# A transformer block on eight cores: loads of the score stacks split by head group, rows of negated maxima on GpSimd's queue

## The chip, the cores and the metric

The kernel runs on the 8 cores of one Trainium2 chip. Each core takes one of eight sequences, does the whole computation for it and shares nothing with the others. The metric is the device time of the slowest core, in microseconds (us). A core has five engines with an instruction stream each: TensorE (PE, matrix products; PEld is its loading of weights), VectorE (DVE), ScalarE (ACT), GpSimd (POOL) and SyncE (SP), which here only issues DMA transfers. They synchronise by semaphores.

## The reference

Per core, x has 1024 tokens of 256 numbers, float32. Cut to what matters:

```python
def _L0_attn_ref(x, W1, b1, W2, b2):
    y = jnp.einsum('bse,ef->bsf', x, W1) + b1
    y = y.reshape(B, S, H, -1).transpose(0, 2, 1, 3)      # 16 heads
    q, k, v = jnp.split(y, 3, axis=-1)                    # 16 numbers per head each
    w = jnp.einsum('bhqd,bhkd->bhqk', q, k) / dk
    w = w * mask - NEG_BIG * (1.0 - mask)                 # causal
    w = jax.nn.softmax(w, axis=-1)
    attn = jnp.einsum('bhqk,bhkd->bhqd', w, v)
    ...
    return jnp.einsum('bse,ef->bsf', attn, W2) + b2

x = x + _layernorm(_L0_attn_ref(_layernorm(x), ...))
x = x + _layernorm(_L0_ffn_ref(_layernorm(x), ...))       # 1 shared and 16 routed experts, the best 8 per token weighted
```

## The kernel before, in words

**Stages.** The first 40 us load and normalise x, transpose it and form the first q and k. Up to about 275 us the attention runs. From there to the end TensorE works through the 17 experts, whose products are written out for both tiles of 512 tokens.

**Numbers in parts.** For accuracy near float32 a number is kept as a high and a low part, and a product is the sum of three (`three_products`, L268, whose matmuls all carry L274). For the scores, the three are stacked along the contraction: `q_stack` (`qs`) holds for a head 16 rows of q high, 16 of q low and 16 of q high, `k_stack` (`ks`) 16 rows of k high, high and low. Two heads lie in one stack of 128 partitions, each in a band of 64. Behind its 48 rows a band of `qs` has two rows with the high and low part of the negated row maximum, and `ks` has ones there, so that one matmul gives score minus maximum.

**How the stacks are filled.** The 16 heads are 4 groups of 4. Group 0 is placed by TensorE itself. q and k of the others are written to DRAM (`store_qk`, L508, 16 transfers) and read back in the new layout by `load_stacks(g0, g1)` (L516): for each band and part two transfers into `qs` (L530, one a tile of 512 queries) and one into `ks` (L527), 18 in all, 16 partitions each. GpSimd sets the constant rows beforehand (`fills`, L481, L610, semaphore `s_fill`). Every landing adds 16 to a semaphore `s_ld`; 18 transfers add `LOADS` = 288.

**Halves and their order.** A half is a group and a tile of 512 queries: `HALVES` = (0,0), (0,1), (1,0), (2,0), (3,0), (1,1), (2,1), (3,1), written n = 0 to 7. For each, TensorE first forms all scores ("first", L1076, L1078), of which VectorE takes row maxima (L853). TensorE transposes these (L1182), VectorE negates and splits them (L874, L876, "negate", semaphore `s_ml`), and four DMAs of 4 KB carry the rows into `qs` (L564, semaphore `s_row`). Then TensorE forms the scores again with the maxima in ("second", L1076, L1078), ScalarE takes the exponential (L985) and TensorE multiplies with v (L1173). ScalarE copies the result of a half (L999), GpSimd gathers its sums by a DMA (L630), VectorE inverts them (L766), GpSimd splits the inverse into three bfloat16 parts (L620, L623), SyncE spreads these by three DMAs (L549), and TensorE (L1096), VectorE (L770), ScalarE (L971) and GpSimd (L634) scale and split the half.

**What sets the order.** `attention_schedule` (L131) writes one list of steps; firsts of one half are mixed with seconds of the one before, and small steps come at written distances. Each engine walks the same list and does its own part of each step, in order, so a wait holds back all that stands behind it on that engine. Seven PSUM banks of 512 columns are handed out in a ring to firsts and seconds; a step waits until the last user of its bank has been read. For halves 0 to 7 there are 15, 20, 60, 45, 46, 25, 41 and 21 steps between "negate" and the first "second" of the half.

SyncE's part in the attention is in this list too: the stores, at n = 0 the rows of maxima and behind them groups 2 and 3 in one load, later rows, parts of inverses and experts' weights (L542). TensorE waits on `s_ld` ahead of the firsts of groups 1, 2 and 3 (L1141).

Of the kernel before, what the change touches and what calls it, by code (L numbers as in the profile page):

```python
# [10 lines left out]
F32 = mybir.dt.float32  # L11
# [9 lines left out]
TILE = 512  # L21
# [4 lines left out]
HG = 4  # L26
# [301 lines left out]
def build(nc, x_in, w1_in, b1c_in, b1v_in, w2_in, gate_in, ebias_in, w_in, ident_in, masks_in,  # L328
# [4 lines left out]
    with ExitStack() as es:  # L333
# [98 lines left out]
        def heads(step, par, c0, c1):  # L432
# [12 lines left out]
        s_ld, s_place, s_placer, s_pl, s_pa, s_pd = (sem(n) for n in (  # L445
            "stacks_loaded", "place_loaded", "place_ready", "placed", "placed_by_scalar", "placed_by_vector"))
# [45 lines left out]
        with nc.Block() as block:  # L492

            @block.sync
            def _(sp):
# [20 lines left out]
                def load_stacks(g0, g1):  # L516

                    sp.wait_ge(s_qkst, STORED[g1 > 2])
                    sp.wait_ge(s_fill, FILLS * (g1 - 1))
                    for which, order in ((0, (0, 1, 0)), (1, (0, 0, 1))):  # L520
                        for par in range(2):
                            for row, part in enumerate(order):
                                src = qk_dram[which, part, g0 * HG * DH:g1 * HG * DH].rearrange(
                                    "(a b d) n -> b d a n", b=2, d=DH)[par]
                                rows = slice(par * BAND + row * DH, par * BAND + (row + 1) * DH)
                                if which:
                                    sp.dma_start(ks[rows, g0 * HG + par:g1 * HG:2].bitcast(F32), src).then_inc(s_ld, 16)  # L527
                                    continue
                                for t in range(NT):
                                    sp.dma_start(qs[rows, t, g0 * PAIRS:g1 * PAIRS].bitcast(F32),  # L530
                                                 src[:, :, t * TILE:(t + 1) * TILE]).then_inc(s_ld, 16)
# [3 lines left out]
                load_stacks(1, 2)  # L535
# [15 lines left out]
                for step in ATTENTION:  # L551
# [4 lines left out]
                    if step.kind == "negate":  # L556

                        n, = step.args
                        g, qh = HALVES[n]
                        sp.wait_ge(s_ml, n + 1)  # L560
                        for par in range(2):
                            for row in range(2):
                                at = par * BAND + ROWS + row
                                sp.dma_start(qs[at:at + 1, qh, g * PAIRS:(g + 1) * PAIRS].bitcast(F32),  # L564
                                             mhl[par * PAIRS * SUB:(par + 1) * PAIRS * SUB, row].bitcast(F32)
                                             ).then_inc(s_row, 16)
                        if n == 0:
                            load_stacks(2, NG)
                        if n == 2:


                            sp.wait_ge(s_set, 5)
                            load_expert(0)
                            sp.wait_ge(s_w2l, 2)
                            load_expert(1)
# [18 lines left out]
            def _(pool):  # L594
# [36 lines left out]

                def low(n):
                    pool.wait_ge(s_ah, n + 1)
                    pool.tensor_tensor(attn(1, *HALVES[n]), on[:, n % 2], attn(0, *HALVES[n]).bitcast(F32),  # L634
                                       ALU.subtract).then_inc(s_al, 1)
# [14 lines left out]
                for step in ATTENTION + EXPERTS:  # L650
                    if step.kind == "low":
                        low(step.args[0])
                    if step.kind == "gather":
                        gather_sums(step.args[0])
                    if step.kind == "parts":
                        split_inverse(step.args[0])
# [361 lines left out]
            def _(pe):  # L1018
# [111 lines left out]
                for step in ATTENTION:  # L1130
# [6 lines left out]
                    if step.kind == "first":  # L1137
                        n, pr, i, part, pars = step.args
                        g, qh = HALVES[n]
                        if g and qh == 0:  # L1140
                            pe.wait_ge(s_ld, LOADS * min(g, 2))  # L1141
# [138 lines left out]
```

## Time and profile before

| | us |
|---|---|
| median of 3 runs (lowest to highest) | 547.19 (547.01 to 547.76) |
| profiled execution, its own time | 547.12 |
| its span on the slowest core, core 4 | 544.2 |
| spans of the eight cores | 541.2 to 544.2 |
| TensorE busy, of the span | 492.4 (90%) |
| VectorE, ScalarE, GpSimd busy | 356.8, 201.4, 176.1 |
| longest wait of TensorE for `k_stack<-qk_scratch`, core 4 | 9.0 |
| the same wait on cores 0 and 2 | 8.3, 9.5 |

The span runs from the first to the last instruction of a core, and the device time holds some 3 us more around it. All rows below are of core 4. "TensorE busy" is modelled from the starts of pipelined matmuls, and neighbours overlap.

### The profile page before, as it was taken

What the parts mean: (1) busy time and instruction counts of PE and PEld (TensorE: products, weight loads), DVE (VectorE), ACT (ScalarE), POOL (GpSimd) and SP (SyncE); (2) the same over time, 40 slices, a digit from 0 to 9 for tenths busy, and PEclk for the clock granted to TensorE, in tenths of its full rate; (3) what the DMA queues carried; (4) which work ended last, traced back from release to release, by engine and by line L of the source; (5) the groups of instructions that cost most, each with busy time, mean ns of one, the idle gap of its engine ahead of it and who ended that gap; (6) DMA issues with size and microseconds to landing.
All of it is one profiled execution on the core that took longest, in us unless ns stands there. A gap on an engine that the chain in (4) does not pass through costs nothing.

```text
span 544.2 us, 7804 instructions; the slowest of 8 cores (541.2 to 544.2 us)
## 1 busy us (share of the span) xinstructions
PE 492.4 (90%) x2940; PEld 391.2 (72%) x2940; DVE 356.8 (66%) x714; ACT 201.4 (37%) x365; POOL 176.1 (32%) x199
## 2 busy tenths in 40 slices
PE   0579984999899989999999999999999999999992
PEld 0459664476676745469878888888888888888881
DVE  1557982458986594445949766656667566676666
ACT  2542131655456367832413232322323223222233
POOL 1997000112211150221304883245532355310002
PEclk9989996999999999999999999999999999999997
DMA  7038893300200010300000311111011110000002
GB/s 178 10 88 168 193 125 46 120 3 4 61 4 3 2 59 4 118 2 1 2 0 2 116 59 59 58 59 59 4 56 59 59 59 0 1 2 0 1 0 77
DMA packets 13916, 26.13 MB, mean 48 GB/s; under 512 B 5388, under 2 KB 8088, under 8 KB 13880
## 3 DMA queue, kind: packets, MB, share of 16 engines
q1 hardware_dynamic: 13192, 24.65, 17.9%
q10 hardware_dynamic: 432, 0.92, 0.7%
q0 software_dynamic: 256, 0.08, 0.4%
q8 instruction: 23, 0.38, 0.3%
q14 instruction: 13, 0.11, 0.1%
HBM read 21.14 MB, written 4.19 MB: 47 GB/s over the span
## 4 chain that ended last, share of the span: by engine, by line
PE 78%; DVE 8%; DMA 6%; ACT 3%; issue 2%; SPq 2%; POOL 1%; ACTq 0%; POOLq 0%
PE banks L274 56%; PE banks L1076 12%; PE banks L1173 6%; DMA k_stack<-qk_scratch 4%; PE banks L1078 2%; DVE max L853 2%; DMA x<-in_x 2%; ACT probs L985 1%; PE banks L1054 1%; SPq L530 1%; PE banks L1026 1%; DVE probs L799 1%; ACT normed L317 1%; DVE norm_x_stats L744 0%; SPq L564 0%
## 5 line engine op out<-in xcount | busy, mean ns | idle before, releaser
L274 PE MATMUL banks<-xT_hi,k_stack 128*128 128x512 f32 x544 | 176.6, 396 | 1.1 <-issue 0.8
L274 PEld LDWEIGHTS banks<-xT_hi,k_stack 128*128 128x128 f32 x544 | 102.3, 188 | 24.7 <-issue 1.7
L853 DVE TENSOR_REDUCE max<-banks 128x1 f32<-128x512 f32 (+3 forms) x160 | 93.6, 626 | 40.2 <-PE banks L1078 29.9
L985 ACT ACTIVATE probs<-banks 128x512 f32<-128x512 f32 (+2 forms) x160 | 82.3, 559 | 85.8 <-PE banks L1078 70.7
L274 PE MATMUL banks<-xT_lo,k_stack 128*128 128x512 f32 x272 | 107.5, 395 | 0.0
L274 PEld LDWEIGHTS banks<-k_stack 128*128 128x128 f32 x816 | 101.9, 190 | 4.3 <-DVE k_stack L783 0.9
L274 PE MATMUL banks<-k_stack 128*128 128x256 f32 x816 | 103.2, 282 | 0.8 <-DVE k_stack L783 0.7
L1007 ACT ACTIVATE probs<-banks 128x512 f32<-128x512 f32 x68 | 40.5, 598 | 162.4 <-PE banks L274 162.3
L777 DVE SCALAR_TENSOR_TENSOR probs<-probs,banks 128x512 f32<-128x512 f32 x68 | 46.7, 687 | 81.8 <-ACT probs L1007 81.7
L643 POOL TENSOR_TENSOR k_stack<-w_stage,one 128x512 fp32r<-128x512 f32 x39 | 44.7, 1146 | 114.1 <-PE banks L274 114.1
L1076 PE MATMUL banks<-k_stack,q_stack 128*128 128x512 f32 (+2 forms) x192 | 68.0, 399 | 11.1 <-DMA k_stack<-qk_scratch 9.0
L1076 PE MATMUL banks<-q_stack,k_stack 128*128 128x512 f32 (+2 forms) x192 | 68.9, 404 | 1.8 <-DVE max L853 1.3
L274 PEld LDWEIGHTS banks<-xT_lo,k_stack 128*128 128x128 f32 x272 | 51.2, 188 | 10.9
L1011 ACT ACTIVATE k_stack<-probs 128x512 fp32r<-128x512 f32 x68 | 42.7, 628 | 35.7 <-DVE probs L779 35.7
L1076 PEld LDWEIGHTS banks<-q_stack,k_stack 128*128 128x128 f32 x192 | 35.8, 192 | 26.8 <-DVE max L853 9.7
L1076 PEld LDWEIGHTS banks<-k_stack,q_stack 128*128 128x128 f32 x192 | 36.2, 192 | 25.9 <-issue 14.1
L799 DVE SCALAR_TENSOR_TENSOR probs<-banks,combine,probs 128x256 f32<-128x256 f32 x128 | 53.0, 475 | 2.4 <-PE banks L274 2.4
L647 POOL TENSOR_TENSOR k_stack<-w_stage,k_stack 128x512 fp32r<-128x512 f32 x39 | 50.7, 1300 | 3.0
L783 DVE TENSOR_TENSOR k_stack<-probs,k_stack 128x512 fp32r<-128x512 f32 x68 | 48.9, 722 | 3.0
L779 DVE SCALAR_TENSOR_TENSOR probs<-probs,banks 128x512 f32<-128x512 f32 x68 | 46.7, 687 | 2.3
L1173 PE MATMUL banks<-probs,v 128*32 128x512 f32 (+3 forms) x384 | 41.0, 500 | 2.8 <-ACT probs L985 2.0
L630 POOL DMA_DIRECT2D sums<-attn_raw x8 | 5.9, 741 | 79.3 <-ACT attn_raw L999 79.3
(117 smaller groups left out, 456.8 us busy)
## 6 DMA issues: line engine op xcount, KB each, us to landing
w_stage<-in_w SPq DMA_DIRECT2D x17, 768.0 KB, 4.4
q_stack<-qk_scratch SPq DMA_DIRECT2D x12, 128.0 KB, 6.9
k_stack<-qk_scratch SPq DMA_DIRECT2D x6, 256.0 KB, 17.1
x<-in_x SPq DMA_DIRECT2D x2, 512.0 KB, 11.1
qk_scratch<-qk_hi SPq DMA_DIRECT2D x4, 256.0 KB, 6.3
qk_scratch<-qk_lo SPq DMA_DIRECT2D x4, 256.0 KB, 6.4
out<-x SPq DMA_DIRECT2D x4, 256.0 KB, 2.3
w_stage<-in_w ACTq DMA_DIRECT2D x1, 768.0 KB, 8.2
```

The source lines that it names most:

```text
L274: last = pe.matmul(out, a(c), b(c), start=(c == 0 and n == 0), stop=(c == chunks - 1 and n == 2))
L643: pool.tensor_tensor(wh[:, r, a].rearrange("p c n -> p (c n)"), es_[w % STAGES][:, a].rearrange("p c n -> p (c n)"), one[:].broadcast_to(( ...
L647: pool.tensor_tensor(wl[:, r, a], es_[w % STAGES][:, a], wh[:, r, a].bitcast(F32), ALU.subtract).then_inc(s_el, 1)
L777: dve.scalar_tensor_tensor(v[:, k], th[:, k], 1.0, ps_g[:, k], ALU.add, ALU.mult).then_inc(s_g, 1)
L779: dve.scalar_tensor_tensor(h[:, r, k], v[:, k], 0.5, ps_u[:, k], ALU.mult, ALU.mult).then_inc(s_h, 1)
L783: dve.tensor_tensor(hl[:, r, k], h[:, r, k], hh[:, r, k].bitcast(F32), ALU.subtract).then_inc(s_hl, 1)
L799: dve.scalar_tensor_tensor(y[:, t, s], ps_y(t)[:, s], combine[:, t, s, w - 1:w], y[:, t, s], ALU.mult, ALU.add).then_inc(s_acc, 1)
L853: dve.tensor_reduce(m[:, par[0]:par[-1] + 1, pr, i % SUB], heads(step, par, 0, seen(n, i, part)), AX.X, ALU.max).then_inc(s_mx, 1)
L985: act.activation(pt[:, key % PROBS, 2 * pr + par[0]:2 * pr + par[-1] + 1, 0:w], heads(step, par, wide - w, wide), ACT.Exp, scale=float(DH) ...
L1011: act.activation(hh[:, n % 2, k], h[:, n % 2, k], ACT.Copy).then_inc(s_hh, 1)
L1076: last = pe.matmul(o, lhs(par), rhs(par), start=True, stop=mask_at is None)
L1173: last = pe.matmul(po[hd * SLOT:(hd + 1) * SLOT, TILE - w:TILE], vs[:, j, col:col + SLOT], pt[:, key % PROBS, hd, 0:w], start=j == 0, stop ...
```

## The change

Two things change. The load of the stacks takes one group at a time, each with a semaphore of its own (`s_ld` becomes a list of three), and groups 2 and 3 are loaded right behind the last store of q and k, each by 18 transfers; before, one set of 18 carried both behind half 0's rows of maxima. And the rows of negated maxima of all eight halves are issued by GpSimd (`place_maxima`) at the same step of the list as before, not by SyncE. The transfer of the first two experts' weights stays at "negate" of half 2 in SyncE's walk, without the wait for that half's maxima.

```diff
-        s_ld, s_place, s_placer, s_pl, s_pa, s_pd = (sem(n) for n in (
-            "stacks_loaded", "place_loaded", "place_ready", "placed", "placed_by_scalar", "placed_by_vector"))
+        s_ld = [sem(f"stacks_loaded{g}") for g in range(1, NG)]
...
-                def load_stacks(g0, g1):
-
-                    sp.wait_ge(s_qkst, STORED[g1 > 2])
-                    sp.wait_ge(s_fill, FILLS * (g1 - 1))
+                def load_stacks(g):
+
+                    sp.wait_ge(s_qkst, STORED[g > 1])
+                    sp.wait_ge(s_fill, FILLS * g)
...
-                                src = qk_dram[which, part, g0 * HG * DH:g1 * HG * DH].rearrange(
+                                src = qk_dram[which, part, g * HG * DH:(g + 1) * HG * DH].rearrange(
...
                     if step.kind == "qk":
                         store_qk(step.args[0])
-                    if step.kind == "negate":
-
-                        n, = step.args
-                        g, qh = HALVES[n]
-                        sp.wait_ge(s_ml, n + 1)
-                        for par in range(2):
-                            for row in range(2):
-                                at = par * BAND + ROWS + row
-                                sp.dma_start(qs[at:at + 1, qh, g * PAIRS:(g + 1) * PAIRS].bitcast(F32),
-                                             mhl[par * PAIRS * SUB:(par + 1) * PAIRS * SUB, row].bitcast(F32)
-                                             ).then_inc(s_row, 16)
-                        if n == 0:
-                            load_stacks(2, NG)
-                        if n == 2:
-
-
-                            sp.wait_ge(s_set, 5)
-                            load_expert(0)
-                            sp.wait_ge(s_w2l, 2)
-                            load_expert(1)
+                        if step.args[0] == len(QK_ORDER) - 1:
+                            load_stacks(2)
+                            load_stacks(3)
+                    if step.kind == "negate" and step.args[0] == 2:
+                        sp.wait_ge(s_set, 5)
+                        load_expert(0)
+                        sp.wait_ge(s_w2l, 2)
+                        load_expert(1)
...
+                def place_maxima(n):
+
+                    g, qh = HALVES[n]
+                    pool.wait_ge(s_ml, n + 1)
+                    for par in range(2):
+                        for row in range(2):
+                            at = par * BAND + ROWS + row
+                            pool.dma_start(qs[at:at + 1, qh, g * PAIRS:(g + 1) * PAIRS].bitcast(F32),
+                                           mhl[par * PAIRS * SUB:(par + 1) * PAIRS * SUB, row].bitcast(F32)
+                                           ).then_inc(s_row, 16)
...
+                    if step.kind == "negate":
+                        place_maxima(step.args[0])
...
                         if g and qh == 0:
-                            pe.wait_ge(s_ld, LOADS * min(g, 2))
+                            pe.wait_ge(s_ld[g - 1], LOADS)
```

SyncE's stream around the last stores, before (a row is a DMA, out<-in, its shape and how many stand in a row; `qk_scratch` is the DRAM copy, `neg_max` the maxima, `w_stage` the experts' weights):

```order
L513 DMA qk_scratch<-qk_hi 128x512
L513 DMA qk_scratch<-qk_lo 128x512
L564 DMA q_stack<-neg_max 1x8x128 x4
L530 DMA q_stack<-qk_scratch 16x4x512 x12
L527 DMA k_stack<-qk_scratch 16x4x1024 x6
L564 DMA q_stack<-neg_max 1x8x128 x8
L542 DMA w_stage<-in_w 128x1536 x2
L549 DMA inverse_by_head<-inverse_parts 4x32x16 x3
```

The same place after the change:

```order
L514 DMA qk_scratch<-qk_hi 128x512
L514 DMA qk_scratch<-qk_lo 128x512
L532 DMA q_stack<-qk_scratch 16x2x512 x12
L528 DMA k_stack<-qk_scratch 16x2x1024 x6
L532 DMA q_stack<-qk_scratch 16x2x512 x12
L528 DMA k_stack<-qk_scratch 16x2x1024 x6
L544 DMA w_stage<-in_w 128x1536 x2
L551 DMA inverse_by_head<-inverse_parts 4x32x16 x6
```

One load of 18 transfers with four heads each has become two of 18 with two heads each (a band holds two heads of a group), directly behind the stores, and the rows of maxima are gone from this queue.

GpSimd's stream from its last fill to half 0's low part, before:

```order
L610 MEMSET q_stack 32x2x1024
L630 DMA sums<-attn_raw 128x1x16
L620 CAST inverse_parts<-inverse 128x16
L623 TENSOR_TENSOR inverse<-inverse,inverse_parts 128x16
L620 CAST inverse_parts<-inverse 128x16
L623 TENSOR_TENSOR inverse<-inverse,inverse_parts 128x16
L620 CAST inverse_parts<-inverse 128x16
L634 TENSOR_TENSOR qk_lo<-attn_raw,qk_hi 128x512
```

And after the change:

```order
L600 MEMSET q_stack 32x2x1024
L629 DMA q_stack<-neg_max 1x8x128 x12
L620 DMA sums<-attn_raw 128x1x16
L610 CAST inverse_parts<-inverse 128x16
L613 TENSOR_TENSOR inverse<-inverse,inverse_parts 128x16
L610 CAST inverse_parts<-inverse 128x16
L613 TENSOR_TENSOR inverse<-inverse,inverse_parts 128x16
L610 CAST inverse_parts<-inverse 128x16
L629 DMA q_stack<-neg_max 1x8x128 x4
L635 TENSOR_TENSOR qk_lo<-attn_raw,qk_hi 128x512
```

Twelve DMAs with the rows of halves 0, 1 and 2 now stand ahead of the gather of half 0's sums, and the four of half 3 ahead of half 0's low part.

## Rows read from the trace of the kernel before

**Rows 1.** Page, the chain that ended last: shares of the span by line.

```profile
PE banks L274 56%; PE banks L1076 12%; PE banks L1173 6%; DMA k_stack<-qk_scratch 4%; PE banks L1078 2%; DVE max L853 2%; DMA x<-in_x 2%; ACT probs L985 1%; PE banks L1054 1%; SPq L530 1%; PE banks L1026 1%; DVE probs L799 1%; ACT normed L317 1%; DVE norm_x_stats L744 0%; SPq L564 0%
```

**Rows 2.** The same chain in order of time: start us, us, what.

```profile
61.56 0.43 SPq L530
...
68.59 19.97 DMA k_stack<-qk_scratch
```

**Rows 3.** Timeline of TensorE: start, us, engine, line, operation, [idle before <-releaser].

```profile
62.09 0.19 PEld L1076 LDWEIGHTS banks<-q_stack,k_stack 128*128 128x128 f32 x1 [0.41 <-DVE max L853]
...
79.47 0.22 PE L1078 MATMUL banks<-mask,ident_r 128*128 128x128 f32 x1
88.70 0.55 PE L1076 MATMUL banks<-k_stack,q_stack 128*128 128x256 f32 x1 [9.01 <-DMA k_stack<-qk_scratch]
...
91.36 0.78 PE L1076 MATMUL banks<-q_stack,k_stack 128*128 128x512 f32 x1
...
107.65 0.38 PE L1096 MATMUL banks<-inverse_by_head,spread 12*128 12x512 bf16 x1
...
109.91 0.36 PE L1076 MATMUL banks<-k_stack,q_stack 128*128 128x256 f32 x1
```

**Rows 4.** Windows: length, busy us (instructions) per engine, granted clock, DMA share, GB/s.

```profile
79.70:88.70 9.00, 0.00 (x1) 0.03 (x1) 0.69 (x1) 0.00 (x0) 0.00 (x0) 0.74 0.81 95
88.70:94.61 5.91, 5.91 (x29) 4.92 (x30) 2.93 (x7) 2.09 (x5) 0.00 (x0) 0.53 0.00 1
...
100.00:140.00 40.00, 39.35 (x287) 27.05 (x287) 26.54 (x49) 22.67 (x46) 7.00 (x19) 1.00 0.17 53
```

**Rows 5.** Timeline of SyncE's queue: the time spent on issuing DMAs.

```profile
38.37 6.42 SPq L530 DMA_DIRECT2D q_stack<-qk_scratch  x12
...
57.75 2.82 SPq L564 DMA_DIRECT2D q_stack<-neg_max  x4
60.67 5.53 SPq L530 DMA_DIRECT2D q_stack<-qk_scratch  x12
...
74.64 22.15 SPq L564 DMA_DIRECT2D q_stack<-neg_max  x8
...
101.55 1.86 SPq L549 DMA_DIRECT2D inverse_by_head<-inverse_parts  x3
```

**Rows 6.** Line L527, loads of k_stack for group 1 alone, 44 to 48 us.

```profile
L527 SPq DMA_DIRECT2D k_stack<-qk_scratch x6: 423/423/424, 44.8 to 47.2; - x6
...
DMA to landing us min/median/max: 3.7/5.1/6.1
```

**Rows 7.** Line L513, the last stores, 52 to 53 us.

```profile
L513 SPq DMA_DIRECT2D qk_scratch<-qk_lo x2: 452/483/514, 51.7 to 52.7; - x2
...
DMA to landing us min/median/max: 6.6/6.6/6.7
```

**Rows 8.** Timeline of GpSimd: last fill, and two gathers of sums.

```profile
50.21 1.81 POOL L610 MEMSET q_stack<- 32x2048 f32 x1
95.17 0.90 POOL L630 DMA_DIRECT2D sums<-attn_raw  x1 [43.16 <-ACT attn_raw L999]
...
218.37 0.78 POOL L630 DMA_DIRECT2D sums<-attn_raw  x1 [5.64 <-ACT attn_raw L999]
```

**Rows 9.** Line L630, all eight gathers: ns min/median/max, and landing.

```profile
L630 POOL DMA_DIRECT2D sums<-attn_raw x8: 691/698/896, 95.2 to 233.5; - x8
...
DMA to landing us min/median/max: 2.1/2.2/4.7
```

**Rows 10.** Timeline of VectorE: maxima of halves 0, 1, 2, and a cast.

```profile
57.44 0.28 DVE L876 SCALAR_TENSOR_TENSOR neg_max<-banks,neg_max 16x128 fp32r<-16x128 f32 x1
...
58.31 13.95 DVE L853 TENSOR_REDUCE max<-banks 128x1 f32<-128x512 f32 x25
...
74.33 0.28 DVE L876 SCALAR_TENSOR_TENSOR neg_max<-banks,neg_max 16x128 fp32r<-16x128 f32 x1
...
93.41 0.28 DVE L876 SCALAR_TENSOR_TENSOR neg_max<-banks,neg_max 16x128 fp32r<-16x128 f32 x1
...
218.79 0.58 DVE L758 CAST k_stack<-w_stage 128x512 fp32r<-128x512 f32 x1
```

More of the change, by code:

```diff
@@ L444, in build @@
         s_qkst = sem("qk_stored")
-        s_ld, s_place, s_placer, s_pl, s_pa, s_pd = (sem(n) for n in (
-            "stacks_loaded", "place_loaded", "place_ready", "placed", "placed_by_scalar", "placed_by_vector"))
+        s_ld = [sem(f"stacks_loaded{g}") for g in range(1, NG)]
+        s_place, s_placer, s_pl, s_pa, s_pd = (sem(n) for n in (
+            "place_loaded", "place_ready", "placed", "placed_by_scalar", "placed_by_vector"))
         s_set = sem("constants_set")
@@ L526, in load_stacks @@
                                 if which:
-                                    sp.dma_start(ks[rows, g0 * HG + par:g1 * HG:2].bitcast(F32), src).then_inc(s_ld, 16)
+                                    sp.dma_start(ks[rows, g * HG + par:(g + 1) * HG:2].bitcast(F32), src
+                                                 ).then_inc(s_ld[g - 1], 16)
                                     continue
                                 for t in range(NT):
-                                    sp.dma_start(qs[rows, t, g0 * PAIRS:g1 * PAIRS].bitcast(F32),
-                                                 src[:, :, t * TILE:(t + 1) * TILE]).then_inc(s_ld, 16)
+                                    sp.dma_start(qs[rows, t, g * PAIRS:(g + 1) * PAIRS].bitcast(F32),
+                                                 src[:, :, t * TILE:(t + 1) * TILE]).then_inc(s_ld[g - 1], 16)
                 for n in range(QK_FIRST):
                     store_qk(n)
-                load_stacks(1, 2)
+                load_stacks(1)
                 sp.wait_ge(s_placer, 1)
```

## The prediction, on record before the result was known

> **What bounds the kernel now.** I read the chain of waits first. Three quarters of the span is TensorE's own work, so only a gap in TensorE's stream is worth anything, and the chain names one: "DMA k_stack<-qk_scratch 4%" [rows 1]. In order of time it shows SyncE's queue issuing a long run of loads from 61.56 us and then a DMA piece of 19.97 us, from the issue of the last load to its landing at 68.59 + 19.97 = 88.56 us [rows 2]. Then TensorE's timeline: after 79.47 + 0.22 = 79.69 us nothing runs until 88.70, with 9.01 us of idle put down to that DMA [rows 3]. The instruction that waits is the first score of half 3, group 2, queue 0. The windows say the rest: in the idle 9.00 us the granted clock is a mean 0.74, in the 5.91 us behind it 0.53 (the lower level, 1.2 of 2.4 GHz, nearly throughout), while TensorE is busy 5.91 of 5.91 us; between 100 and 140 us it is 1.00 with TensorE busy 39.35 of 40 [rows 4]. So the wait costs twice: 9.0 us of nothing and 5.9 us at half speed, in a program that is bound by TensorE afterwards.
>
> Why the load is late: its 18 transfers carry groups 2 and 3 together (3.15 MB: 12 of 128 KB, 6 of 256 KB) and count on one semaphore, so group 2's first score waits for group 3's bytes as well. From the first issue at 60.67 [rows 5] to 88.56 is 27.9 us, some 113 GB/s. Group 1, the same shapes with half the bytes, was issued from 38.37 [rows 5] and its last transfer at 47.2 with a landing of at most 6.1 us [rows 6], so done by 53.3: 14.9 us. The same rate; the load is limited by transfer, and half the bytes take half the time.
>
> **Part 1, loads by group, ahead of the rows of maxima.** SyncE's queue now waits only for the last store before it loads group 2. That store was issued at 52.7 and landed within 6.7 us [rows 7], so at 59.4; GpSimd's fills ended at 50.21 + 1.81 = 52.02 [rows 8] and hold nothing. Group 2 is therefore there at 59.4 + 14.9 = 74.3 us (by half of the old 27.9 us, 73.4). TensorE asks for it at 79.7. The 9.0 us go whole, with 5.4 us to spare. The number of issues rises from 18 to 36; at 0.46 us each (5.53 us for 12 [rows 5]) they end at 59.4 + 36 x 0.46 = 76.0 us, ahead of the transfers, so they cost nothing. Group 3 has all bytes by 59.4 + 27.9 = 87.3 us. TensorE first asks for it in half 4, at 109.91 in the old trace [rows 3], some 11 us earlier in the new one: 98.9, with 11 us to spare. The first experts' weights are queued behind group 3 and used only in the splits of the weights, behind half 4's start; nothing.
>
> The clock: if TensorE doesn't stand, I take the upper level for the stretch that ran at half, 5.91 us at 0.53. It was busy throughout [rows 4], so at full speed it needs 5.91 x 0.53 / 1.00 = 3.1 us; gain 2.8 us. Lower end 0 (the clock stays down for another reason), upper end 2.95.
>
> **Part 2, rows of maxima by GpSimd's queue.** 8 halves x 4 DMAs of 4 KB leave SyncE's queue and enter GpSimd's. The trace has no such DMA on GpSimd, so I bound it. GpSimd's own DMA, the 8 KB gather of sums, keeps it busy 0.69 to 0.90 us and lands 2.1 to 4.7 us after its issue [rows 9]; the 4.7 is the one at 95.17 [rows 8]. Four back to back: at best 4 x 0.69 = 2.8 us until the last is issued; at worst each waits for the one before, 4 x 2.2 = 8.8 us in all. I take 0.8 us each and, where loads run beside, the 4.7 us landing.
>
> Half 0: the maxima are ready at 57.44 + 0.28 = 57.72 [rows 10]. With 0.3 us to start, the fourth DMA starts at 60.4 and lands between 62.5 and 65.1 (serial: 66.8). TensorE's first second score is at 62.09, and what it waited for there was a bank that VectorE had to free, 0.41 us [rows 3]: it runs a ring of seven banks ahead of VectorE. So it can stand for about six reductions before VectorE starves, and these take 13.95 / 25 = 0.56 us each [rows 10]: 3.3 us of cover, against a wait of 0.4 to 3.0 us. I cost it at 0. If the cover goes, it costs what exceeds 3.3 us (serial: 1.4).
>
> Half 1 matters more. The maxima are ready at 74.33 + 0.28 = 74.61 [rows 10]. In the old trace SyncE queued their rows behind the loads at 74.64 [rows 5], and TensorE used them at 91.36, 2.66 us of half-speed work after 88.70 [rows 3]; in the new one it comes there at 79.7 + 1.4 = 81.1. By GpSimd: start 74.9, fourth issue 77.3, landing 79.4 to 82.0 (serial: 83.7). Wait of 0 to 0.9 us (2.6); I take 0.9, since group 3's load runs beside all of it.
>
> Half 2: its four DMAs now stand ahead of the gather of half 0's sums in GpSimd's stream. In the old trace the maxima are ready at 93.41 + 0.28 = 93.69 [rows 10] and the gather issues at 95.17 [rows 8]; in the new one the gather comes about 93.7 + 0.3 + 3.2 = 97.2 on the old scale, 2.0 us later. Behind it wait the inverse, its parts, SyncE's three DMAs at 101.55 [rows 5] and TensorE's spread at 107.65 [rows 3]. SyncE's three issues end at 103.41; with a landing of 2.2 us the old slack is 107.65 - 105.6 = 2.0 us, just used up. I add 0.3 us. Halves 3 to 7 have one group of four DMAs each, and 21 to 46 steps of the schedule between maxima and first use, against 15 for half 0, which I cost at 0; these too.
>
> One rule of the Trainium skill speaks against this part. The trace has a gather of 0.78 us at 218.37 while VectorE ran a cast from SBUF to SBUF at 218.79 [rows 8, 10], against 0.69 at best. The page "SBUF — State Buffer", section "🔬 SBUF: two separate sides", says that VectorE in such a copy locks GpSimd out of the port by which it writes descriptors, and gives about 620 ns alone and 3100 ns overlapped. By that figure four held DMAs would cost some 10 us (an estimate from that page), and the time would be that of the first rival below. In this kernel VectorE runs reductions out of PSUM behind both ready times, 57.72 and 74.61 [rows 10], so the sum goes by the 0.8 us; the trace bears the rule out by 0.09 us at most.
>
> **Sum.** -9.0 (idle) -2.8 (clock) +0.9 (half 1) +0.3 (spread) = -10.6 us. The profiled execution took 547.12 us for a span of 544.2, beside a median of 547.19, so the two can be treated as one: 547.19 - 10.6 = 536.6 us. The expert stage behind it is TensorE end to end and moves as a block.
>
> **The rivals.**
> *The rows give way to the loads (chance 0.13).* GpSimd's packets share the 16 DMA engines with a load that keeps them full until 87.3 us. For it: the one gather of 4.7 us ran as the experts' weights came in. Against: all others land in 2.1 to 2.4 us. If the rows of half 1 land only as group 3's load ends, TensorE stands from 81.1 to 87.3, the clock falls as before, and the gain is 91.36 - 87.3 - 0.2 = 3.9 us: 543.3 us. The Trainium skill, "DMA: Bandwidth & Descriptors", section "🔬 Queues, rings and completion order", has each DMA engine go round-robin between queues by packet. By that rule a row waits for some packets and not for the queue; it would leave this rival as the tail of the forecast, and the gather's 4.7 us agrees.
>
> *The idle goes, the half clock stays (0.10).* TensorE is fed in bursts at 80 us, or waits briefly several times. Then only 9.0 - 1.2 = 7.8 us are gained: 539.4 us. For it: 0.53 behind one wait; against: 1.00 for all of 100 to 140 with waits in it [rows 4].
>
> *Slower (0.04).* Half 0's rows, issued 58.0 to 60.4, get through only behind the 36 loads that start at 59.4, at 87.3 us. TensorE stands at its step of 62.09 for 25.2 us, of which 3.3 are covered; 21.9 lost against 11.8 gained is 10.1 us slower: 557.3 us. It decides from a landing past 62.1 + 3.3 + 11.8 = 77.2 us; half 0's rows would have to take 17 us. Nothing in the trace is that long but the loads themselves.
>
> *No change (0.02).* Group 2's and 3's transfers run beside each other, so that the last of group 2 lands with the last of group 3: the wait stays. Against: group 1's last transfer landed 6.1 us after its issue [rows 6], the last of this load 19.97 us [rows 2]; transfers finish by their place in the queue, and group 2's are all ahead.
>
> **How the numbers follow.** Forecast 0.71, with a range of its own of 535.2 (no stall, 547.2 - 11.95) to 539. Range for 8 in 10: 534.9, just beyond the full gain, to 542.0, which takes in the serial bounds (+1.4, +1.7) and the half clock and leaves out the two rivals above it. Faster by over 0.2% (1.1 us, about what can be told here): all but the last two rivals, 0.94; within 0.2%: 0.02; slower 0.04.
>
> **What would show it.** No idle of TensorE for a load of k_stack; group 2's last landing near 74 us, group 3's near 87; granted clock 1.00 from 58 to 100 us; half 1's first second score at 81 to 82 us; each row DMA on GpSimd at 0.7 to 0.9 us; the expert stage beginning some 11 us earlier and as long as before. I am wrong if TensorE waits on the rows for over 1 us after 81, if the clock still falls near 80, or if the distance gained at 100 us isn't kept to the end.

## The result, and the profile after

The changed kernel takes 543.02 us (median of 7 runs, 540.99 to 544.75) beside 547.01 for the kernel before in the same series: a ratio of 0.9918, interval 0.9899 to 0.9936. In some runs of e1, e4, e7, e9 (below) and of the kernel before, the cores of one die or of both ran at a lower clock; the ratios leave these runs out, the medians of e1, e4, e7 and e9 hold them. The changed kernel is faster, but by 4.0 us instead of the 10.6 forecast, and it lies 1.0 us outside the range. The page of the profiled execution (543.2 us) shows that the wait which the change aimed at is gone and another has come:

```profile
span 541.1 us, 7823 instructions; the slowest of 8 cores (533.4 to 541.1 us)
...
PE banks L274 56%; PE banks L1079 13%; PE banks L1176 6%; DMA q_stack<-neg_max 2%; DVE max L856 2%; PE banks L1081 2%; DMA x<-in_x 2%; ACT probs L988 1%; PE banks L1057 1%; POOL q_stack L629 1%; PE banks L1029 1%; DVE probs L802 1%; ACT normed L317 1%; DVE norm_x_stats L747 0%; DVE norm_y_stats L295 0%
...
L1079 PE MATMUL banks<-q_stack,k_stack 128*128 128x512 f32 (+2 forms) x192 | 70.3, 412 | 7.8 <-DMA q_stack<-neg_max 6.3
```

Where the chain had "DMA k_stack<-qk_scratch 4%" [rows 1] it now has "DMA q_stack<-neg_max 2%": the rows of maxima. The next thing to see is that the cores differ. Before, their spans lay between 541.2 and 544.2 us. Now (spans and mean granted clock of the cores, some of the eight):

```profile
core 0: 539.6 us, clock 0.979
core 1: 541.1 us, clock 0.977
core 2: 533.4 us, clock 0.987
...
core 4: 534.2 us, clock 0.987
```

Against their own spans before (542.6, 543.2 and 544.2 us), core 1 gains 1.5 us, core 2 gains 9.8 and core 4 gains 10.0. The best cores gain about what was forecast, and the metric takes the worst. Which ones are worst changes from run to run (in the run of 544.75 us core 5 took 542.6 and core 0 took 532.6), so this is no property of a core.

TensorE's timeline on a good core, core 2:

```profile
62.21 0.51 PE L1079 MATMUL banks<-q_stack,k_stack 128*128 128x512 f32 x1 [1.44 <-DMA q_stack<-neg_max]
...
80.11 0.27 PE L1185 MATMUL banks<-ident,max 128*16 128x128 f32 x1
81.23 0.47 PE L1079 MATMUL banks<-q_stack,k_stack 128*128 128x512 f32 x1 [0.85 <-DMA q_stack<-neg_max]
...
98.82 0.36 PE L1079 MATMUL banks<-k_stack,q_stack 128*128 128x256 f32 x1
```

and on the slowest, core 1:

```profile
62.42 0.77 PE L1079 MATMUL banks<-q_stack,k_stack 128*128 128x512 f32 x1 [2.20 <-DMA q_stack<-neg_max]
...
81.82 0.27 PE L1185 MATMUL banks<-ident,max 128*16 128x128 f32 x1
86.21 0.77 PE L1079 MATMUL banks<-q_stack,k_stack 128*128 128x512 f32 x1 [4.12 <-DMA q_stack<-neg_max]
...
106.38 0.36 PE L1079 MATMUL banks<-k_stack,q_stack 128*128 128x256 f32 x1
```

In each, the first row is half 0's first second score, the second the transposition of half 2's maxima, the third half 1's first second score, the last the first score of half 4, which stood at 109.91 on core 4 before [rows 3]. Against core 4 before, core 2 gains 11.1 us up to there (98.9 was forecast, 98.82 measured), core 1 gains 3.5. The difference of 7.56 us divides at these rows: 0.21 at the first; 1.50 between first and second (81.82 - 80.11 - 0.21), the stretch of half 0; 3.27 in the wait for half 1's rows (4.12 - 0.85); 2.58 between the third and the last row (20.17 against 17.59). The granted clock of core 1 accounts for the last (columns as in [rows 4]):

```profile
59.30:82.10 22.80, 20.40 (x120) 16.07 (x120) 19.25 (x37) 7.39 (x14) 2.00 (x4) 0.85 0.99 136
82.09:86.21 4.12, 0.00 (x1) 0.03 (x1) 1.63 (x4) 0.00 (x0) 0.00 (x0) 0.99 0.94 248
86.21:90.00 3.79, 3.79 (x17) 2.69 (x18) 1.21 (x3) 2.09 (x4) 2.29 (x5) 0.50 0.37 134
90.00:100.00 10.00, 9.44 (x50) 4.69 (x49) 3.08 (x6) 6.04 (x13) 1.46 (x6) 0.85 0.06 4
```

TensorE stands for 4.12 us, and behind it comes the lower level, 0.50, as behind the 9.0 us before. The stretch of half 0 has a mean of 0.85. On core 2 the clock is 1.00 in all of 80 to 100 us, and between 58 and 80 us it has a mean of 0.92.

The steps that went as forecast, on core 1. SyncE's queue (columns as in [rows 5]):

```profile
57.22 5.43 SPq L532 DMA_DIRECT2D q_stack<-qk_scratch  x12
62.69 2.74 SPq L528 DMA_DIRECT2D k_stack<-qk_scratch  x6
65.53 7.05 SPq L532 DMA_DIRECT2D q_stack<-qk_scratch  x12
72.63 3.29 SPq L528 DMA_DIRECT2D k_stack<-qk_scratch  x6
75.97 8.09 SPq L544 DMA_DIRECT2D w_stage<-in_w  x2
```

Group 2's last load is issued at 65.0 us and lands within 7.4, so the group is there by 72.4 (74.3 was forecast) and no core waits for it. Group 3's last loads and the rows of half 1 are read side by side; the first answer is of line L528, 67 to 80 us:

```profile
L528 SPq DMA_DIRECT2D k_stack<-qk_scratch x6: 415/422/983, 72.6 to 74.9; - x6
...
DMA to landing us min/median/max: 6.1/7.4/8.7
```

and the second of line L629, the rows of half 1:

```profile
L629 POOL DMA_DIRECT2D q_stack<-neg_max x4: 497/504/515, 75.8 to 77.3; - x4
...
who waited for it (us, times):
  PE banks L1079: 4.1, 1
...
DMA to landing us min/median/max: 8.1/8.8/8.9
```

Issuing a row costs GpSimd 0.50 us, less than the 0.8 taken and than the lower bound of 0.69. But 4 KB take 8.8 us to land, where I had 4.7. The last lands at 77.3 + 8.8 = 86.1 us. Group 3 is complete by 74.9 + 8.7 = 83.6 (87.3 was forecast), and behind it in SyncE's queue are two experts' weights. The busy tenths of the 16 DMA engines in 40 slices from 75.8 to 86.2 us, and what the queues carried:

```profile
DMA  9959999996989699979989949979999995962098
GB/s 142 126 71 181 158 110 126 158 173 79 158 110 158 79 189 142 126 95 158 158 95 174 199 63 169 160 142 236 354 378 378 386 386 170 296 71 47 24 402 331
...
q1 hardware_dynamic: 483, 1.84, 99.3%
q0 software_dynamic: 128, 0.02, 1.5%
```

The engines are nearly full until about 84.9 us, then all but idle for half a microsecond, and full again as experts' weights come in. GpSimd's queue has 1.5% of their time, SyncE's the rest. The packets of the rows (queue q0) show the order: none of the 128 ran before 80.8 us, 5 us after the first issue, 32 ran by 83.6, when group 3 was complete, and 93 in the 1.3 us behind that:

```profile
q0 software_dynamic: 93, 0.01, 6.1%
```

So on this core the rows got through in the main when the stacks were in. Over the cores the latest of half 1's rows lands 9.4, 8.9, 5.5, 7.5, 5.1, 7.2, 7.1 and 8.3 us after its issue, and TensorE waits 4.75, 4.12, 0.85, 2.37, 0, 2.52, 2.46 and 3.65 us. Half 0's rows, issued as group 2's load was starting, landed in 1.6 to 4.0 us. VectorE is held as well: it may overwrite the maxima with those of half 2 only when half 1's rows have landed, and it waits 3.1 us for that on core 0 and 2.5 on core 1; what this costs beside TensorE's own wait is not shown.

### The profile page after: what moved, and what is told of

Its sections match the earlier page's. It is cut to its first block, busy times and chain, and to the rows that moved or that the text cites. A ratio compares the mean times of both kernels' runs of the same rounds, so it can differ in the third digit from the quotient of the medians.

```text
span 541.1 us, 7823 instructions; the slowest of 8 cores (533.4 to 541.1 us)
## 1 busy us (share of the span) xinstructions
PE 494.9 (91%) x2940; PEld 393.6 (73%) x2940; DVE 357.6 (66%) x714; ACT 202.0 (37%) x365; POOL 193.1 (36%) x231
## 4 chain that ended last, share of the span: by engine, by line
PE 80%; DVE 8%; DMA 4%; ACT 3%; POOL 2%; issue 2%; ACTq 0%; POOLq 0%
PE banks L274 56%; PE banks L1079 13%; PE banks L1176 6%; DMA q_stack<-neg_max 2%; DVE max L856 2%; PE banks L1081 2%; DMA x<-in_x 2%; ACT probs L988 1%; PE banks L1057 1%; POOL q_stack L629 1%; PE banks L1029 1%; DVE probs L802 1%; ACT normed L317 1%; DVE norm_x_stats L747 0%; DVE norm_y_stats L295 0%
## 5 line engine op out<-in xcount | busy, mean ns | idle before, releaser
L988 ACT ACTIVATE probs<-banks 128x512 f32<-128x512 f32 (+2 forms) x160 | 82.5, 560 | 84.0 <-PE banks L1081 63.6
L1079 PE MATMUL banks<-q_stack,k_stack 128*128 128x512 f32 (+2 forms) x192 | 70.3, 412 | 7.8 <-DMA q_stack<-neg_max 6.3
L629 POOL DMA_DIRECT2D q_stack<-neg_max x32 | 16.5, 523 | 62.3 <-DVE neg_max L879 62.3
```

The costliest lines, as they stand in the source:

```text
L988: act.activation(pt[:, key % PROBS, 2 * pr + par[0]:2 * pr + par[-1] + 1, 0:w], heads(step, par, wide - w, wide), ACT.Exp, scale=float(DH) ...
L1079: last = pe.matmul(o, lhs(par), rhs(par), start=True, stop=mask_at is None)
```

## The experiments

The theory (T) that I held behind the result: half 1's rows are late because their packets share the DMA engines with group 3's load; take the load out of their way, or put the rows ahead of it, and the forecast gain comes. Rivals: GpSimd's queue itself is slow (R1, theory S of e1); nothing is lost there, and the clock falls for other reasons (R2). Each ratio is against the kernel before, run on the same chip in the same series. The experiments are called e1 to e10.

**e1: hold group 3's load until half 1's rows have landed** (changed kernel with this edit).

```diff
                         load_stacks(2)
+                        sp.wait_ge(s_row, 64 * 2)
                         load_stacks(3)
```

> Edit: SyncE loads group 3 only when half 1's rows of maxima have landed; nothing else differs from the changed kernel. Theory T (traffic): half 1's rows landed 6.7 to 9.4 us after issue on most cores of the changed kernel because group 3's load filled the 16 DMA engines. T expects landings of 1.6 to 2.7 us for half 1 on all cores, no wait of TensorE for them, group 3 there at about 77 + 15 = 92 us, before its first use near 98, granted clock 1.00 from 80 us on, and 536 to 539 us (what remains is half 0's wait beside group 2's load). Theory S (software queue): GpSimd's DMAs land late in that stretch whatever else moves. S expects 6 us and more again, TensorE waiting 2 to 5 us, and 542 to 544 us.

Median 542.41 us, ratio 0.9882 (0.9855 to 0.9910). The rows of half 1, core 0:

```profile
L630 POOL DMA_DIRECT2D q_stack<-neg_max x4: 497/504/513, 76.5 to 78.0; - x4
...
DMA to landing us min/median/max: 1.5/1.6/1.6
```

The same four DMAs from the same queue land in 1.6 us at most on every core, and no core waits for half 1's rows any more. That rules out R1 as the whole cause: without the load the queue is quick. But the gain is only 6.5 us by the ratio, less than theory T's 536 to 539: the load that was held back now runs beside the gather of half 0's sums, and VectorE waits for those, 6.2 us on the slowest core. The delay went to the next small transfer. Core 0 also ran at a mean clock of 0.61 from 63 to 71 us, behind a standstill of 2.46 us at half 0 (half 0's rows landed at 63.6 us and TensorE went on at 63.68, though the trace names VectorE), while core 1 stood for 2.32 us there and kept 1.00:

```profile
core 0: us, PE busy (x) PEld busy (x) DVE busy (x) ACT busy (x) POOL busy (x), PEclk, DMA share, GB/s
63.00:71.00 8.00, 7.32 (x32) 6.07 (x32) 6.49 (x13) 2.87 (x5) 0.00 (x0) 0.61 0.90 115
...
core 1: us, PE busy (x) PEld busy (x) DVE busy (x) ACT busy (x) POOL busy (x), PEclk, DMA share, GB/s
63.00:71.00 8.00, 7.61 (x52) 6.03 (x52) 7.65 (x17) 4.23 (x8) 0.00 (x0) 1.00 0.56 69
```

In the same stretch core 1 executes 52 matmuls and core 0 32. Core 1's span was 530.2 us, the best of this run. So the seven banks do cover a wait of 2.3 us, as long as the clock stays up; on core 0, where it fell, VectorE was busy for 6.49 of the 8.00 us against 7.65, so TensorE was no longer ahead of it there.

**e2: rows on SyncE again, loads of groups 2 and 3 split and put behind the rows of halves 0 and 1** (kernel before with this edit).

```diff
-                        if n == 0:
-                            load_stacks(2, NG)
+                        if n < 2:
+                            load_stacks(n + 2)
```

> Edit: rows of maxima stay with SyncE as before the change; the load is split by group with a semaphore each, group 2 behind half 0's rows, group 3 behind half 1's rows. T: half 0's rows go out with the queue empty, half 1's stand behind the tail of group 2's load (issued 60.7, landed near 75.6) and ahead of group 3's; TensorE waits for neither; 535 to 538 us, the full gain of 9 to 12 us. S expects the same, since nothing goes by GpSimd. A third theory (C: most of the lost gain is TensorE's clock, which falls on any short wait) expects a clock of 1.00 from 58 us on only if no wait is left; any wait of over 1 us would show as 0.9 or less.

Median 536.22 us (535.13 to 538.24), ratio 0.9804 (0.9783 to 0.9826): the forecast gain, without GpSimd. SyncE's queue on core 3:

```profile
57.24 2.84 SPq L565 DMA_DIRECT2D q_stack<-neg_max  x4
60.18 5.59 SPq L532 DMA_DIRECT2D q_stack<-qk_scratch  x12
65.82 3.93 SPq L528 DMA_DIRECT2D k_stack<-qk_scratch  x6
74.13 2.71 SPq L565 DMA_DIRECT2D q_stack<-neg_max  x4
76.95 6.32 SPq L532 DMA_DIRECT2D q_stack<-qk_scratch  x12
```

Group 2's half of the load is in when half 1's rows are issued at 74.13: the DMA engines of this core are 1% busy from 74 to 76 us. Group 3's half comes after. No core waits for rows or stacks, and the granted clock of all cores is 0.99 to 1.00 from 58 to 100 us. That rules R2 out for the loss of this change: without the late rows the time is there. What is left is the gather of sums (VectorE waits 1.4 to 3.4 us for it) and behind it TensorE's wait for inverse_by_head, 0.3 to 2.4 us. Behind the longest of these, 2.38 us on core 3, the clock had a mean of 0.72 from 98 to 102 us; core 3 was the slowest, at 536.3 us.

**e3: rows of halves 0 and 1 by ScalarE's hardware queue** (changed kernel with this edit).

```diff
+                    if step.kind == "negate" and step.args[0] < 2:
+                        ...
+                                act.dma_start(qs[...], mhl[...]).then_inc(s_rowa, 16)
```

> Edit: rows of halves 0 and 1 are issued by ScalarE's hardware queue, with the loads of groups 2 and 3 where the changed kernel has them; halves 2 to 7 stay on GpSimd. T: the queue is not what matters, the packets share the same engines: half 1's rows are late here too, TensorE waits 1 to 5 us for them, 541 to 544 us. S: a hardware queue lands its rows in about 2 us, no wait, 536 to 538 us. ScalarE spends some 2.6 us on each of the two issues in either case.

Median 540.57 us (539.17 to 542.02), ratio 0.9872 (0.9849 to 0.9896). The wait for half 1's rows was 0.55 us on core 1 and nothing elsewhere, but not because they were quick. ScalarE's queue on core 1:

```profile
75.72 2.60 ACTq L1002 DMA_DIRECT2D q_stack<-neg_max  x4
```

and TensorE's wait that ended with them:

```profile
85.63 0.47 PE L1091 MATMUL banks<-q_stack,k_stack 128*128 128x512 f32 x1 [0.55 <-DMA q_stack<-neg_max]
```

They were there 9.9 us after the first issue (10.4 in the changed kernel, 75.8 to 86.2): on this core, the only one that shows it by a wait, a hardware queue is as late beside this load. Neither forecast held: T had waits of 1 to 5 us and 541 to 544 us, S had quick rows and 536 to 538 us. The waits are shorter since ScalarE, busy for 2.6 to 3.2 us with each four issues, holds TensorE back (2.8 to 3.1 us of wait for `probs`), and TensorE reaches the step later.

**e4 and e8: the two parts of the change alone.** The rows only, e4 (kernel before, rows by GpSimd, one load of groups 2 and 3 as it was):

```diff
-                                sp.dma_start(qs[...], mhl[...]).then_inc(s_row, 16)
+                            pool.dma_start(qs[...], mhl[...]).then_inc(s_row, 16)
```

> Edit: the kernel before with one part of the change: rows of maxima by GpSimd, one load for groups 2 and 3 at its old place behind the negation of half 0 in the list. T and S: the wait for k_stack of 8 to 9 us stays, since the semaphore still needs all bytes; the load starts up to 1.3 us earlier, as half 0's issues no longer stand ahead of it; 545.5 to 547.5 us. If the rows alone cost, it is slower than before: over 548 us.

Median 546.60 us, ratio 0.9985 (0.9971 to 1.0000): nothing that can be told. TensorE still waits for the load, 3.8 to 10.2 us over the cores, on core 3:

```profile
PE banks L1081 <- DMA k_stack<-qk_scratch: 10.2, 1, 10.2
```

This trace also has GpSimd's rows of half 1 beside the undivided load. On core 3:

```profile
L631 POOL DMA_DIRECT2D q_stack<-neg_max x4: 497/506/515, 72.3 to 73.8; - x4
...
DMA to landing us min/median/max: 13.5/13.8/14.0
```

None of their packets ran before 83 us, and the last row landed at 87.3 us or later, as the load ended (TensorE went on with `k_stack` at 87.29). Over the cores such a row took 9.1 to 14.0 us, and the last one landed 0 to 2.5 us behind the load. Here the rows gave way to the load altogether. It cost nothing only because TensorE stood for the load itself.

The loads only, e8 (both loads behind the last store, rows left with SyncE):

```diff
+                        if step.args[0] == len(QK_ORDER) - 1:
+                            load_stacks(2)
+                            load_stacks(3)
```

> Edit: the other part of the change alone: groups 2 and 3 loaded group by group right behind the last store, rows of maxima left with SyncE at their steps, so behind 36 load issues in its stream and behind their bytes in its queue. T: half 0's rows can be issued only at about 76 us and land behind both groups near 88 us, where TensorE wanted them at 62; it stands 20 us and more there, less the cover of VectorE's 3 us, and the 9 us wait for k_stack is gone: 552 to 560 us. If SyncE's order did not matter (rows overtaking the loads), it would be near 537 us.

Median 559.70 us (558.86 to 561.34), ratio 1.0223 (1.0192 to 1.0253): slower by 12 us. Half 0's rows stand behind 36 issues, and TensorE (core 5) waits 24.93 us for them:

```profile
87.39 0.77 PE L1087 MATMUL banks<-q_stack,k_stack 128*128 128x512 f32 x1 [24.93 <-DMA q_stack<-neg_max]
```

This is the place and nearly the size that the prediction's slower rival gave to it (25.2 us of standing, 557.3 us), though here the rows are late by their place in SyncE's stream and not by giving way. So the loads can't go ahead of the rows unless the rows leave the queue, the two parts need each other, and both together bring less than half of what e2 brings.

**e5: two DMAs of 8 KB for each half instead of four of 4 KB** (changed kernel with this edit).

```diff
-                    for par in range(2):
-                        for row in range(2):
-                            ...
+                    for row in range(2):
+                        pool.dma_start(qs[ROWS + row:BAND + ROWS + row + 1:BAND, ...],
+                                       mhl[:, row]).then_inc(s_row, 16)
```

> Edit: the changed kernel with two DMAs of 8 KB for the rows of a half on GpSimd's queue, not four of 4 KB; loads as they are. Theory U (turns): each DMA of GpSimd's queue needs its turns beside the load's packets on the DMA engines, so the time from first issue to last landing grows with the number of DMAs: half 1's rows are there after some 4 to 6 us of 9 to 10, TensorE waits 0 to 2.5 us for them, 539 to 541.5 us. Theory V (latency): each landing is late by the same amount however many are in flight, 6 us and more for each of the two; only the 1 us of issue is saved; 542 to 543.5 us.

Median 539.57 us (538.85 to 540.94), ratio 0.9850 (0.9812 to 0.9887), some 3.7 us better than the changed kernel by the ratios. The trace has 64 packets for a half instead of 128. On core 1:

```profile
L627 POOL DMA_DIRECT2D q_stack<-neg_max x2: 557/558/560, 72.7 to 73.2; - x2
...
  PE banks L1076: 2.8, 1
...
DMA to landing us min/median/max: 7.5/8.0/8.4
```

The largest landing is 4.8 to 8.4 us over the cores, a mean of 6.6 against 7.4 with four; and the last DMA starts 0.55 us after the first and not 1.5. Of the 1.8 us that the rows gain, 0.95 is issue and 0.8 landing. The issue is sure. The landing is not: it scatters by several microseconds between cores, and the second profile of the changed kernel (e9) has a mean of 7.7. The time is inside U's range and below V's, but the DMAs still take 3.9 to 8.4 us to land (V had 6 and more), so whether fewer turns shorten the landing is not shown.

**e7: hold group 2's load for half 0's rows and group 3's for half 1's** (changed kernel with this edit).

```diff
+                            sp.wait_ge(s_row, 64)
                             load_stacks(2)
+                            sp.wait_ge(s_row, 64 * 2)
                             load_stacks(3)
```

> Edit: the changed kernel, with group 2's load held until half 0's rows have landed and group 3's until half 1's have; rows by GpSimd. In e1_hold3 cores that waited 2 to 3 us for half 0's rows ran at a granted clock of 0.84 to 0.92 between 58 and 80 us. T expects landings under 2.7 us for half 0 on all cores, no or under 1 us of wait, clock 1.00 there, and 536 to 538.5 us, with what is left in the late gather of half 0's sums beside group 3's load. S expects half 0's rows still late, 3 us and more, and 539 to 542 us as e1_hold3.

Median 539.52 us, ratio 0.9839 (0.9808 to 0.9869). Half 0's rows land in 1.6 to 1.9 us, half 1's in 1.5 to 1.6. The rows are waited for nowhere, the clock is 1.00 in 58 to 80 and 80 to 100 us on all cores, which is T's account, though the time is above its range. The waits that are left are those for the sums (1.7 to 5.0 us on VectorE) and on four cores inverse_by_head. The slowest, core 3:

```profile
PE banks L1101 <- DMA inverse_by_head<-inverse_parts: 2.1, 1, 2.1
```

**e6: the first two experts' weights behind half 0's inverse parts** (e2 with this edit).

```diff
+                    if step.kind == "part_rows" and step.args[0] == 0:
+                        ...
+                        load_expert(0)
+                        ...
+                        load_expert(1)
```

> Edit: e2_sp_rows (rows by SyncE, group 3's load behind half 1's rows) with the first two experts' weights loaded behind SyncE's DMAs of half 0's inverse parts, not ahead of them. In e2_sp_rows TensorE waited 0.3 to 2.4 us for inverse_by_head on all eight cores, these DMAs being queued behind 1.5 MB of weights. Expected: that wait is gone or under 0.5 us, 534.5 to 535.5 us. If the wait comes from the gather of sums alone, which lands late beside group 3's load on GpSimd's queue, it stays and the time is that of e2_sp_rows, 536.

Median 535.90 us (535.03 to 536.38), ratio 0.9779 (0.9754 to 0.9804). It has the lowest median of all, 0.3 us under that of e2, which these runs can't tell from nothing. The spans of the cores lie closer in the profiled execution (530.0 to 532.9 us against 530.7 to 536.3), and TensorE waits for no DMA between 55 and 110 us: the wait that the edit aimed at is gone. VectorE still waits for the sums, and TensorE has no wait behind it. On core 0:

```profile
DVE inverse L776 <- DMA sums<-attn_raw: 3.9, 1, 3.9
```

**e9: the changed kernel once more**, unedited, in the series of e8 and e10.

> Edit: none, the changed kernel once more, on the same chip and beside the same runs of the kernel before as e10. 541 to 544.5 us, with other cores slow than in its first profile: half 1's rows land at random between 3 and 9 us.

Median 544.33 us, ratio 0.9925 (0.9902 to 0.9948): the result repeats. Core 3, the slowest this time (541.2 us), waited 2.40 us at half 0 and 3.74 at half 1; cores 4 and 5 took 533.7 and 532.9.

**e10: the gathers of sums by ScalarE's hardware queue** (e6 with this edit).

```diff
-                    pool.dma_start(sums[:, n % 2], on[DH::SLOT, n % 2]).then_inc(s_sum, 16)
+                        act.dma_start(sums[:, n % 2], on[DH::SLOT, n % 2]).then_inc(s_sums[n % 2], 16)
```

> Edit: e6_late_weights, with the gathers of sums issued by ScalarE's hardware queue as well, two semaphores in turn, so that GpSimd issues no DMA at all. In e6_late_weights VectorE waited 1.6 to 4.2 us for half 0's sums beside group 3's load, TensorE not at all. T (the load's traffic delays any queue): the wait of VectorE for the first sums stays at 1.5 us and more, and the time is 535 to 536.5 us, as e6. S (GpSimd's queue is what is late): the wait goes below 0.5 us; the time then is 534.5 to 535.5 us.

Median 537.04 us (536.39 to 537.22), ratio 0.9806 (0.9789 to 0.9823), no better than e6 and above both forecasts. VectorE's wait falls to at most 0.8 us, against what T said of it. But the landing doesn't fall to what it was. Of core 4, ScalarE's queue:

```profile
82.81 1.10 ACTq L1012 DMA_DIRECT2D sums<-attn_raw  x1
```

and VectorE behind it:

```profile
88.67 0.25 DVE L775 RECIPROCAL inverse<-sums 128x16 f32<-128x16 f32 x1 [0.84 <-DMA sums<-attn_raw]
```

That is 5.9 us from issue to use, 5.4 to 5.9 on the four cores that wait and at most 4.8 on the others, against landings of 4.8 to 7.5 us by GpSimd's queue in e6 and 2.1 to 2.4 us for all but one of them before [rows 9]. A hardware queue is late beside the load too; how much of the rest is GpSimd's queue isn't settled.

## Why the prediction was wrong

**What held.** The diagnosis, the end of the wait for k_stack, group 2's arrival (72.4 us on core 1 against 74.3), group 3's ahead of its use, the expert stage moved as a block. On cores where the rows came in time the gain is the forecast one: core 2 starts half 4 at 98.82 us (98.9), and its span is 533.4 where 544.2 - 10.6 gives 533.6 (against its own span before, 543.2, it gains 9.8). TensorE waited for the spread on no core of the changed kernel, so the 0.3 us were not needed.

**The step that failed: the landing of half 1's rows.** The prediction took 4.7 us for it "since group 3's load runs beside all of it", and the serial bound of its sum was 2.6 us of wait. Measured are 3.4 to 9.4 us and waits up to 4.75. The 4.7 was the one gather beside experts' weights [rows 9], used as if it were the size of the effect, where it was one draw of it; a load that keeps the engines full for some 28 us was not in the trace beside any small DMA. e1 (1.6 us without the load) shows the cause, e3 and e10 that a hardware queue is late too. What came is the rival "the rows give way to the loads", at 543.3 us, to which I gave 0.13; the median is 543.02. Its mechanism holds in full in e4 and in part here: on core 1 the rows came 2.5 us after group 3's last bytes, three quarters of their packets behind them and beside the experts' weights, put down at nothing in part 1; on core 2 they came 1.8 us before. That its number fits to 0.3 us is in part luck: it had 6.2 us of standing at half 1, where core 1 stood 4.12, and nothing lost at half 0. Against that rival I had set the Trainium skill, "DMA: Bandwidth & Descriptors", section "🔬 Queues, rings and completion order": round-robin between queues by packet, so a row waits for some packets and not for the queue. Core 2 agrees (the rows were there at 75.6 + 5.5 = 81.1 us, ahead of group 3's last bytes at 82.9). e4 does not: its rows landed with the load or behind it on all eight cores, and on core 3 no packet of them ran for over 9 us. The measurement decides; whether these packets waited for their turn, or were not there to take one, is open. I had no price of a turn, and made a bound out of a rule. The Trainium skill, "DMA: Bandwidth & Descriptors", section "Issuing engines are not separate DMA queues", says that DMAs of any engine run on the same 16 engines and interleave. e3 and e10 agree, as ScalarE's DMAs are late beside the load too, and e8 against the changed kernel shows what leaving SyncE's queue does save, the place in it.

**The clock term.** The 2.8 us at half clock were counted as gained whole. That needed TensorE not to stand. On core 1 a new standstill of 4.12 us brought 0.50 back, and the stretch to half 4 took 2.58 us more than on core 2. In the sum, wait and clock were separate terms; in fact the second hangs on the first. The prediction did say that the clock would fall in the rival, and not that it could in the forecast.

**Half 0's cover.** The 3.3 us of banks were costed as full cover. On cores 1 and 3 TensorE stood for 2.20 and 2.26 us, within the cover, the clock fell to a mean of 0.84 between 58 and 80 us, and core 1 lost 1.50 us against core 2. With the clock up a wait of 2.32 us cost nothing (e1, core 1). The cover was counted in reductions of VectorE and assumed a TensorE at full speed behind the wait. Why the clock falls after some waits and not after others is open: on core 4 it stayed at 1.00 behind 1.73 us, and on core 0 it was 0.50 from 64 to 66 us behind an idle of only 0.78 us, put down to VectorE. In e6, core 0 has the same dip with no wait for a DMA at all, and its span, 532.5 us, lies within the 530.0 to 532.9 of that run.

**The metric.** The prediction summed one core and took typical values. With latencies that scatter, the time is that of the worst of eight: the median core of the profiled run has 537.4 us, the slowest 541.1.

**VectorE's lock** (the Trainium skill, "SBUF — State Buffer", section "🔬 SBUF: two separate sides") doesn't show: half 1's rows took 0.50 to 0.52 us each to issue on every core, and landed in 1.6 us at most once the load was held (e1).

## What to carry to other kernels

A small DMA on which the bound engine waits should be issued when the DMA engines aren't full. Moving it to another engine's queue takes away the place in line and not the traffic, and a bulk load split around the small DMAs on one queue (e2, e6: -2.0 and -2.2%) beats both parts of this change together (-0.8%). A latency that scatters between cores is to be priced by its worst draw out of eight, and with the clock that a standstill of 2 to 4 us may cost TensorE behind it.

## What the runs showed of the hardware

A 4 KB DMA from GpSimd lands in 1.6 us with the DMA engines 3% busy (e1), in 3.4 to 9.4 us beside group 3's load in the changed kernel, and in 9.1 to 14.0 us beside the undivided load (e4). An 8 KB gather lands in 2.1 to 2.4 us without the load [rows 9] and in 4.8 to 7.5 us beside group 3's (e6). Issuing a row takes GpSimd 0.50 us, where SyncE takes 0.68 (2.71 us for four in e2) and ScalarE 0.65 (2.60 for four in e3). The stack loads move some 113 GB/s before and 136 GB/s on core 1 of the changed kernel (59.3 to 82.1 us) with the engines full; the window from 75.8 to 86.2 us has slices of 354 to 386 GB/s on the same engines as the experts' weights come in. So the load that delays the rows is full in time and not in bytes.
